# Attention on one core: value products of a step in one piece, then maxima, scores and maxima in one stream

**Profile.** How to read it: one execution, slowest core, us unless ns; L and a number is a source line. 1 busy time by engine, 2 the same in 40 slices (tenths; PEclk the granted TensorE clock), 3 DMA queues, 4 the chain that set the end, 5 groups by cost and what they waited for, 6 DMA issues and landing times. The chain is left out here.

```text
span 3831.5 us, 74791 instructions
## 1 busy us (share of the span) xinstructions
PE 3477.2 (91%) x29508; PEld 1878.6 (49%) x29508; DVE 3169.6 (83%) x5212; ACT 2416.4 (63%) x2796; POOL 454.2 (12%) x711
## 2 busy tenths in 40 slices
PE   8789999999999999999999999999994848799960
PEld 8734444444444444444444444444442524488850
DVE  6679999999999999999999999999963762244447
ACT  3328888888888888888888888888881111143420
POOL 3402100000000000000000000000001326122226
PEclk9959999999999999999999999999997978899985
DMA  5622321322222222322212322322306624333348
GB/s 162 166 37 57 50 29 31 42 29 31 41 29 31 42 29 30 43 29 30 43 30 30 43 29 29 43 29 29 43 5 206 234 106 157 123 115 122 119 134 275
DMA packets 127754, 276.24 MB, mean 72 GB/s; under 512 B 31472, under 2 KB 34704, under 8 KB 119200
## 3 DMA queue, kind: packets, MB, share of 16 engines
q1 hardware_dynamic: 102912, 198.73, 24.9%
q0 software_dynamic: 19888, 64.35, 5.5%
q10 hardware_dynamic: 4608, 8.39, 0.6%
HBM read 185.17 MB, written 85.01 MB: 71 GB/s over the span
## 5 line engine op out<-in xcount | busy, mean ns | idle before, releaser
L637 DVE TENSOR_REDUCE blockmax<-ps_m 128x1 f32<-128x512 f32 x4096 | 2571.1, 686 | 89.4 <-PE ps_m L522 87.6
L619 ACT ACTIVATE probs<-ps_s 128x1024 f32<-128x1024 f32 x2048 | 2098.7, 1025 | 503.3 <-PE ps_s L576 503.2
L544 PE MATMUL ps_o<-probs,vs 128*32 128x256 f32 x16384 | 1312.2, 392 | 11.8 <-ACT result L606 11.7
L576 PE MATMUL ps_s<-qT,kT 50*128 50x512 f32 x4096 | 1031.2, 498 | 1.2 <-DMA qT<-shiftT 1.2
L522 PE MATMUL ps_m<-kT,qT 48*128 48x512 f32 x4096 | 900.3, 417 | 30.1 <-DMA kT<-scratch_k_parts 27.5
L576 PEld LDWEIGHTS ps_s<-qT,kT 50*128 50x128 f32 x4096 | 383.1, 183 | 846.7 <-issue 797.7
L522 PEld LDWEIGHTS ps_m<-kT,qT 48*128 48x128 f32 x4096 | 676.7, 188 | 73.0 <-DVE blockmax L637 42.7
L544 PEld LDWEIGHTS ps_o<-probs,vs 128*32 128x32 f32 x16384 | 324.7, 108 | 515.4 <-issue 505.9
L448 POOL CAST negparts<-negmax 128x16 fp32r<-128x16 f32 x64 | 12.6, 196 | 1794.3 <-DVE negmax L645 1794.3
L783 PE MATMUL ps_w<-wo,attnT 128*128 128x512 f32 x256 | 127.5, 645 | 65.9 <-DMA gate<-in_gate_wT 33.5
L1433 DVE TENSOR_TENSOR moe_hid<-ps_mu,moe_gated 128x256 f32<-128x256 f32 (+1 forms) x120 | 50.3, 419 | 141.2 <-PE ps_mu L1330 141.2
(11 more groups left out here) (163 smaller groups left out, 2335.6 us busy)
## 6 DMA issues: line engine op xcount, KB each, us to landing
kT<-scratch_k_parts SPq DMA_DIRECT2D x384, 128.0 KB, 4.6
qT<-scratch_q_parts SPq DMA_DIRECT2D x384, 64.0 KB, 4.5
scratch_y_slots<-moe_y SPq DMA_DIRECT2D x40, 512.0 KB, 2.8
scratch_q_parts<-stage SPq DMA_DIRECT2D x32, 512.0 KB, 6.3
xt<-in_xT SPq DMA_DIRECT2D x8, 1024.0 KB, 5.2
scratch_attnT<-result SPq DMA_DIRECT2D x256, 32.0 KB
attnT<-scratch_attnT SPq DMA_DIRECT2D x8, 1024.0 KB
inv<-scratch_sums SPq DMA_DIRECT2D x32, 256.0 KB
```

Source lines behind the costliest of these rows:

```text
L544: last = nc.tensor.matmul(ps_o[32 * j:32 * j + 32, part * (CH // 2):(part + 1) * (CH // 2)], vs[r % 2][:, s, :], probs[s % NR][:, col:col ...
L576: last_mm = nc.tensor.matmul(ps_s[h][:, half * CH:(half + 1) * CH], kT[r][rows, s * P:(s + 1) * P], qT[r][rows, h * CH:(h + 1) * CH], star ...
L619: nc.scalar.activation(probs[s % NR][:, h * 2 * CH:(h + 1) * 2 * CH], ps_s[h][:, :], ACT.Exp).then_inc(probs_ready, 1)
L637: nc.vector.reduce_max(blockmax[par][:, u, kb:kb + 1], bank("max", m)[:, :], AX.X)\
```

**Old kernel.**

| | us |
|---|---|
| time, median of 3 runs | 3826.11 (3822.72 to 3826.79) |
| the profiled execution, time / span | 3833.2 / 3831.5 |
| TensorE busy | 3477.2 (91%) |
| VectorE busy | 3169.6 (83%), of it the maxima (L637) 2571.1 |
| ScalarE busy | 2416.4 (63%), of it the exponentials (L619) 2098.7 |
| value products (L544), scores (L576), maxima (L522) on TensorE | 1312.2, 1031.2, 900.3 |

**Computes.**

```python
    B, T, C = x.shape              # 2, 2048, 512
    hd = C // N_HEADS              # 16
    rep = N_HEADS // N_KV_HEADS    # 4
    q = (x @ wq).reshape(B, T, N_HEADS, hd)
    k = (x @ wk).reshape(B, T, N_KV_HEADS, hd)
    v = (x @ wv).reshape(B, T, N_KV_HEADS, hd)
    ...
    scores = jnp.einsum('bhtd,bhsd->bhts', q, k) / jnp.sqrt(jnp.float32(hd))
    weights = jax.nn.softmax(scores, axis=-1)
    out = jnp.einsum('bhts,bhsd->bhtd', weights, v)
    out = out.transpose(0, 2, 1, 3).reshape(B, T, C)
    return out @ wo
```

**Patch.**

`weigh` loses its halves: it makes the products of a whole step, 512 columns for each head, two steps back. In a step TensorE now takes the value products first, then two maxima, both pairs of scores, and two maxima. ScalarE's copy of a finished result comes after the second exponential of a group's first step instead of the first one of its second step.

```diff
--- before.py
+++ after.py
@@ -316,7 +316,7 @@
     NMAX = UNITS * KB
     PER = NMAX // NS
     AHEAD = 4
-    BACK = 3
+    BACK = 2
     TURN = NS - AHEAD + 1
     NM_BANK = 3
     identf, v_all, w2 = keep["identf"], keep["v_all"], keep["w2"]
@@ -531,21 +531,18 @@
                 nc.tensor.transpose(bank("shift", 0)[:, 0:P], negparts[:, :].bitcast(F32), identf[:, :])\
                     .then_inc(shift_turned, 1)
 
-            def weigh(i, r, s, part):
-
-                if part == 0:
-                    pe.wait_ge(probs_ready, i * 2 * NS + 2 * s + 2)
-                if s == 0 and part == 0:
+            def weigh(i, r, s):
+
+                pe.wait_ge(probs_ready, i * 2 * NS + 2 * s + 2)
+                if s == 0:
                     pe.wait_ge(v_staged, i + 1)
-                    if not (isinstance(i, int) and i == 0):
+                    if i:
                         pe.wait_ge(out_copied, i)
                 for j in range(REP):
-                    col = (j % 2 * 2 + j // 2) * CH + part * (CH // 2)
-                    last = nc.tensor.matmul(ps_o[32 * j:32 * j + 32, part * (CH // 2):(part + 1) * (CH // 2)],
-                                            vs[r % 2][:, s, :], probs[s % NR][:, col:col + CH // 2],
-                                            start=(s == 0 and part == 0), stop=(s == NS - 1 and part == 1))
-                if part == 1:
-                    last.then_inc(probs_used, 1)
+                    col = (j % 2 * 2 + j // 2) * CH
+                    last = nc.tensor.matmul(ps_o[32 * j:32 * j + 32, :], vs[r % 2][:, s, :],
+                                            probs[s % NR][:, col:col + CH], start=(s == 0), stop=(s == NS - 1))
+                last.then_inc(probs_used, 1)
 
             def emit_max(i, n, r, s, q, last):
                 to = max_step(s)[0]
@@ -566,6 +563,12 @@
                     i = U * n + r
                     start = first and r == 0
                     for s in range(NS):
+                        if s >= BACK:
+                            weigh(i, r, s - BACK)
+                        elif not start:
+                            weigh(i - 1, (r - 1) % 2, NS + s - BACK)
+                        emit_max(i, n, r, s, 0, last)
+                        emit_max(i, n, r, s, 1, last)
                         for h in range(2):
                             if s == 0 and h == 0:
                                 pe.wait_ge(shift_loaded[r], (n + 1) * 2 * NPART * 16)
@@ -577,19 +580,14 @@
                                                            kT[r][rows, s * P:(s + 1) * P],
                                                            qT[r][rows, h * CH:(h + 1) * CH], start=True, stop=True)
                             last_mm.then_inc(scores_ready, 1)
-                            for q in (2 * h, 2 * h + 1):
-                                emit_max(i, n, r, s, q, last)
-                            if s == TURN and h == 1 and not (last and r == U - 1):
-                                turn_shift(i, last and r == U - 2)
-                            back = 2 * s + h - BACK
-                            if back >= 0:
-                                weigh(i, r, back // 2, back % 2)
-                            elif not start:
-                                weigh(i - 1, (r - 1) % 2, NS + back // 2, back % 2)
+                        emit_max(i, n, r, s, 2, last)
+                        emit_max(i, n, r, s, 3, last)
+                        if s == TURN and not (last and r == U - 1):
+                            turn_shift(i, last and r == U - 2)
 
             unrolled(pe, BODIES, body)
-            for back in range(2 * NS - BACK, 2 * NS):
-                weigh(NI - 1, (NI - 1) % 2, back // 2, back % 2)
+            for s in range(NS - BACK, NS):
+                weigh(NI - 1, (NI - 1) % 2, s)
 
         @block.scalar
         def _(act):
@@ -618,7 +616,7 @@
                                 act.wait_ge(probs_used, i * NS + s - NR + 1)
                             nc.scalar.activation(probs[s % NR][:, h * 2 * CH:(h + 1) * 2 * CH], ps_s[h][:, :],
                                                  ACT.Exp).then_inc(probs_ready, 1)
-                            if 2 * s + h == BACK - 1 and not start:
+                            if s == 0 and h == 1 and not start:
                                 copy_out(i - 1, (r + 1) % 2)
                         if s == TURN and not (last and r == U - 1):
                             take_shift(i + 1, r, n + 1)
```

**Outcome.** Run time went up by 4.1%.

The kernel after takes 3984.36 us (median of 4 runs, 3984.06 to 3988.23) against 3826.45 us before on the same chip: a ratio of 1.0414 with a 95% interval of 1.0396 to 1.0432, so 158 us slower.

What follows compares the result with a forecast made beforehand. VectorE was to bound the kernel at 2.46 us a step: 0.75 us a group, with the copy gap up to 1.0, times 64 saves 48 to 63 us. Less a part: 3785 us, 8 times in 10 between 3750 and 3838.

Steps and rivals of the forecast that it cites:

- TensorE, not VectorE, holds the kernel before at 0.628 us a maximum: Attention stage before: TensorE takes 2.52 us per four maxima and sets the pace, while VectorE can go at 0.616.
- The 0.616 us: VectorE's spacing of the seven maxima right after negmax, taken as the pace it can reach, against 0.628 later.
- TensorE's step shrinks to some 2.1 us: Attention step after: value products some 1.0 us plus four pairs of row halves some 1.1 instead of 1.38.
- the block of values to 1.0: A step's value products, 512 columns in one piece, cost some 1.0 us: 2 x 0.57 less one start-up.
- VectorE becomes the limit: Attention step after: 4 x 0.616 = 2.46 us, 0.05 us less a step, 0.75 us a group over 16 steps.
- The wait of the value products for the copy of the last result: A gap of 0.22 us in a group, expected to go because the copy now has a whole step.
- The gap of 0.59 us at the transposed shift: A gap in each group of queries at the transposed shift, expected to stay at 0.59 us.
- The rival: Three maxima banks: fourth maximum waits, value block follows; 2.56 us a step, some 3870 us; any slower result had chance 0.23.

**Why the prediction was wrong.**

The prediction was 3785 us, faster; the kernel took 3984.36 us, 158 us slower.

**The cause.** Maxima pass from TensorE to VectorE through three banks. After the change the step's fourth maximum waits until VectorE has read the first; the whole block of value products stands behind it in TensorE's program; and the next step's first maximum stands behind the block. One reduction, one block and the latencies between them make 0.68 + 0.06 + 0.43 + 1.00 + 0.53 = 2.70 us a step, against 2.52 before. The ring was there before, through half a block and one pair of scores: the change puts 1.00 us of value products on it instead of 0.57, takes the scores' 0.34 us off it, and the last link, from a maximum's start to VectorE, grows from 0.43 to 0.53, which makes 0.19 us more. Over 1024 steps that is some 195 us, against 158 measured; what came back between the groups was not taken apart. In the step after, TensorE waits 0.51 us for VectorE and VectorE 0.22 us for TensorE. That the ring sets the step was shown by reducing only half the columns of each maximum in the changed kernel: VectorE was then idle 0.97 us of every step, TensorE's program was the same, and the step fell by just one reduction's shortening, from 2.70 to 2.44 us, the time to 3689.93 us.

**Point by point.**

- *TensorE, not VectorE, holds the kernel before at 0.628 us a maximum, and VectorE could go faster.* The second half is right, by more than was said: 0.599 us between maxima in the changed kernel. The 0.616 us was the mean of six intervals after a group's negation (`negmax`), four of 0.60 us and one of 0.70, longer than a whole reduction, in which VectorE waited. The first half is wrong. With VectorE reading only half the columns of each maximum in the kernel before, a step took 2.48 us and the kernel 3756.51, so TensorE's own work falls short of 2.52. The ring set the pace already: a reduction and the load it frees 0.74, that load to the value products 0.43, half a block 0.57, a pair of scores 0.34, a maximum to its reader 0.43, in all 2.51 us, against 2.52 a step. It stood above both TensorE's 2.48 and VectorE's 4 x 0.599 = 2.40.
- *TensorE's step shrinks to some 2.1 us, the block of values to 1.0.* Right: at most 2.19 without its wait, and the block 1.00. But the single piece has no part in it. With two pieces of 256 columns back to back at the same place the block also took 1.00 us and the kernel 3988.49 us.
- *So VectorE becomes the limit, at 2.46 us a step.* This is the step that failed. It compared two engines' sums of work and took the larger; the limit was the dependence between them, 2.70 us, above both sums. A cheaper TensorE bought only a wait of 0.51 us. TensorE's work shrank from 2.48 to at most 2.19 us, and the step grew from 2.52 to 2.70.
- *The wait of the value products for the copy of the last result goes.* Right and small: 11.7 us in all before, none after. The gap of 0.59 us at the transposed shift, which was to stay, became 0.71.
- *The rival: the fourth maximum waits for the first to be read, and the value block follows.* This is what happened, and it was given too low a chance because it was priced too low: 0.59 + 0.2 + 1.14 + 0.63 = 2.56 us and 3870 us. The measured links are 0.59 (0.06 from the read to the held load, 0.53 from the next maximum's start to its reader) + 0.43 + 1.00 + 0.68 = 2.70 us. The link from the maximum to the value block was put at 0.2 us, without a row for it, and measured 0.43; VectorE's share was taken from its spacing (0.63), but a ring contains the whole of a reduction (0.68); only the block was put too high. Priced with the latencies the ring stands well above VectorE's 2.46.

That gathering the values in one place, and not merging scores and maxima, does the harm was shown by a kernel with one piece a step and scores and maxima in their old order: it took 4225.34 us, since a pair of scores (0.34 us) then lies on the ring as well, for 2.94 us a step. Merging is a gain for a kernel with the values in one piece; it was not enough. Whether it is one with the value products left in halves was not run.

The value products hardly waited for their own operands: TensorE was idle 0.7 us in all before them, and in each step they started 0.43 us after the held weight load. The Trainium skill, "TensorE: Matmul & The Clock Gate", section "Step-by-step: what each phase is for", says that matmuls stay in program order and only weight loads are pulled ahead. The trace of the changed kernel agrees: the scores' loads start 0.23 us ahead of their products (1519.22 and 1519.45), and the block stays behind the maximum that is held for 0.51 us. A fourth bank for the maxima might widen the ring; it was not tried, and neither was another place for the block. The Trainium skill, "PSUM — Partial Sum Buffer", section "Specifications (TRN2)", gives eight banks of 512 float32 values in each partition. The kernel's tiles, four for scores, three for maxima and one for the output, are eight such banks. No run here tests that limit.

**What to carry to other kernels.**

When two nearly matched engines hand tiles over through few buffers, do not compare their sums of work alone: follow the ring from "buffer read" through all that the producer's program puts before its next tile, with whole durations and latencies, and compare that with the step. A block of unrelated work that stands in halves puts one half on such a ring; gathered, it puts all of itself there, and that can cost more than the saved changes of kind. The test for a ring is to shorten one link on the engine that looks idle: if the step shrinks by that link's shortening, once, the link lies on the ring.

**What was not expected of the hardware.**

- The value products of a step took 1.00 us as eight instructions of 512 columns and as sixteen of 256. A half of eight instructions with other work around it took 0.57 us, so the two halves apart cost 2 x 0.57 - 1.00 = 0.14 us more than together: one more change between value products and row halves and back costs that, however the columns are cut.
- A maximum right behind the value block was readable 0.53 us after its start, one behind a pair of scores 0.43 us. The first pair behind the block shows records of 0.50 us, later ones 0.39. Its weight load starts with it (1519.11 and 1519.12), while the scores' loads start 0.23 us ahead of their products. Whether that is the cause was not tested.
- A reduction of 512 columns took 0.684 us alone and 0.599 us in a row; of 256 columns 0.419 us alone and (1.46 - 0.419) / 3 = 0.347 us in a row. A row hides some 0.07 to 0.09 us of each, which a ring has to pay.
- A wait can hide behind overlapping records: the loads for the maxima were busy 676.7 us before and 414.5 us when VectorE read half, with the same count and means of 188 and 189 ns. Before, the second load of a pair started some 0.14 us late, while the first one's record still ran, so that no idle time was counted.
